# Causal attention in one kernel: scores held in step with the next item's maximum passes, two maxima DMAs for four, weighings whole in the first half of the items

## The edit

Four parts. (1) The plan holds back the scores of an item so that the share of its exponentials done does not run ahead of the share of the next item's passes made (less a lead, plus an allowance); two weights of the plan for the split of maxima and the arrival of the rows are changed too. (2) A weighing is planned as one piece in the items 0 to 15, whatever its width, and as before in the items 16 to 31. (3) The maxima of an item are placed by two DMAs of two rows each, for which VectorE writes the two fp16 parts in another column order. (4) The SyncE queue places an item's maxima before it waits for and issues a later item's query loads, where both fall on the same pass.

```diff
--- before.py
+++ after.py
@@ -51,7 +51,7 @@
 PROBS = 4
 Q_SLOTS = 8
 Q_LOAD = DMA * 6
-Q_USE = Q_LOAD + DMA * 4
+Q_USE = Q_LOAD + DMA * 2
 SCORE_BANKS = 3
 UNIT_SLOTS = 2
 REST_SLOTS = 2
@@ -77,7 +77,8 @@
     weigh_start = 130
     exp_start, exp_column, exp_least = 100, 0.85, 220
     max_start, max_column = 115, 1.04
-    split, rows = 1900, 3000
+    split, rows = 1500, 4000
+    lead, ahead = 6500, 2000
     take, invert, put = 710, 250, 710
     select, normalise = 650, 620
     add, project = 420, 1000
@@ -130,10 +131,26 @@
         def read_time(u):
             return W.add if u[0] is None else W.max_start + W.max_column * columns(u)
 
+        def in_pace(h):
+
+
+            n = steps[h // 2][0]
+            if n + 1 == N_ITEMS or to_make[n + 1] == 0:
+                return True
+            whole = sum(exp_time(s) for s in range(START[n], START[n + 1])) * J
+            done = sum(exp_time(s) for s in range(START[n], h // 2)) * J + (h % 2) * exp_time(h // 2) * 2
+            made_part = 1 - to_make[n + 1] / columns_of[n + 1]
+            return done <= made_part * max(whole - W.lead, 0) + W.ahead
+
         def at(times, index):
             if index < 0:
                 return 0.0
             return times[index] + W.notice if index < len(times) else NEVER
+
+        columns_of = {m: 0 for m in range(N_ITEMS)}
+        for u in passes:
+            columns_of[u[0]] += columns(u)
+        to_make = dict(columns_of)
 
         while True:
             now = free["pe"]
@@ -149,7 +166,7 @@
                 u = projections[0][1]
                 unit_at = max(now, projections[0][0], at(read, len(made) - UNIT_SLOTS), rested.get(u[1], NEVER))
             score_at = NEVER
-            if pair < 2 * N_STEPS:
+            if pair < 2 * N_STEPS and in_pace(pair):
                 score_at = max(now, at(exped, 2 * pair + 1 - SCORE_BANKS), rows.get(steps[pair // 2][0], NEVER))
             weigh_at, piece, whole = NEVER, 0.0, 0
             if step < N_STEPS and step < pair // 2:
@@ -158,7 +175,7 @@
                 if pos == 0 and n:
                     weigh_at = max(weigh_at, taken.get(n - 1, NEVER))
                 whole = width[step]
-                pieces = 2 if whole > 2 * P else 1
+                pieces = 2 if whole > 2 * P and n >= N_ITEMS // 2 else 1
                 piece = W.weigh_switch * in_row_tiles + W.weigh_start + 4 * W.score_column * whole / pieces
 
 
@@ -224,6 +241,7 @@
                     length = W.project
                 else:
                     passes.popleft()
+                    to_make[u[0]] -= columns(u)
                     length = max(W.row + W.score_column * columns(u) / 2, 60) + (W.mask if u[1] is None else 0)
                 free["pe"] = begin + length
                 made.append(begin + length + W.score_latency)
@@ -849,26 +867,24 @@
             def place_maxima(m):
                 sp.wait_ge(m_ready, m + 1)
                 for par in range(2):
-                    for part in range(2):
-                        row = par * HALF + SK + part
-                        base = (part * 2 + par) * 8
-                        sp.dma_start(q_st[row:row + 1, m % Q_SLOTS, :, :].rearrange("p r (t n) -> p (r t) n", t=NT),
-                                     mrows[base:base + 8, m % 2, :]).then_inc(q_in[m % Q_SLOTS], DMA)
+                    row = par * HALF + SK
+                    sp.dma_start(q_st[row:row + 2, m % Q_SLOTS, :, :].rearrange("p r (t n) -> p (r t) n", t=NT),
+                                 mrows[par * 16:par * 16 + 16, m % 2, :]).then_inc(q_in[m % Q_SLOTS], DMA)
 
             for c in range(2):
                 sp.wait_ge(kept.rest_out[c], DMA * NCH // 2)
             for p in range(N_PAIRS // 2, N_PAIRS // 2 + REST_SLOTS):
                 load_rest(p)
             for k, u in enumerate(UNITS):
+                if u[0] is None:
+                    store(k, u[1], u[2])
+                elif PLAN.last_unit[u[0]] == k:
+                    place_maxima(u[0])
                 for m in PLAN.queries_at.get(k, ()):
                     sp.wait_ge(s2_ready, START[m - Q_SLOTS + 1] * J)
                     load_q(sp, kept, parts_d, m)
                 for p in PLAN.rest_at.get(k, ()):
                     load_rest(p)
-                if u[0] is None:
-                    store(k, u[1], u[2])
-                elif PLAN.last_unit[u[0]] == k:
-                    place_maxima(u[0])
             for n in range(2):
                 sp.wait_ge(out_done[n], N_PAIRS // 4 * NT * DMA)
 
@@ -1022,9 +1038,11 @@
                 wait(dve, m_ready, m)
                 link(v.tensor_reduce(out=negmax[:, :], in_=maxes[:, 0:qc + 1, :].rearrange("p k c -> p c k"),
                                      axis=AX.X, op=ALU.max, negate=True))
-                link(v.tensor_scalar(mparts[:, 0:16], negmax[:, :], 1.0 / HI, None, ALU.mult))
-                link(v.scalar_tensor_tensor(mparts[:, 16:32], mparts[:, 0:16], -HI, negmax[:, :],
-                                            op0=ALU.mult, op1=ALU.add))
+                high, low = (mparts[:, :].rearrange("p (par part c) -> p par part c", par=2, part=2)[:, :, i, :]
+                             for i in range(2))
+                whole = negmax[:, :].rearrange("p (par c) -> p par c", par=2)
+                link(v.tensor_scalar(high, whole, 1.0 / HI, None, ALU.mult))
+                link(v.scalar_tensor_tensor(low, high, -HI, whole, op0=ALU.mult, op1=ALU.add))
                 assert done[0] == SPLIT_STEPS
                 if m >= 2:
                     dve.wait_ge(q_in[(m - 2) % Q_SLOTS], ((m - 2) // Q_SLOTS + 1) * Q_USE)
```

## The program it belongs to

```python
x = L0_attn_x                                   # (1, 4096, 256)
xn = layernorm(x)
q, k, v = split(xn @ w_qkv)                     # 16 heads of 16
scores = einsum('bhqd,bhkd->bhqk', q, k) / 4, causal
out = (softmax(scores) @ v) @ w_out
x = x + out + ffn(xn)                           # base, plus down, relu, up, conv of a chosen expert
```

## Where the time went without the edit

| | before |
|---|---|
| median of 3 runs | 1724.43 us (1722.64 to 1727.1) |
| the profiled execution: its own time, span | 1721.04 us, 1719.3 us |
| TensorE matmul busy | 1562.3 us (91%) |
| VectorE busy | 1399.6 us (81%) |
| ScalarE busy | 1220.3 us (71%) |
| VectorE maxima L1002, 1152 instructions | 1222.9 us |
| ScalarE exponentials L967, 2304 instructions | 1164.3 us |
| issue of one maxima DMA (L855), median of 128 | 635 ns |
| chain of waits, shares | PE 58%, DVE 21%, ACT 4%, SP queue 3% |

### One profiled run, no edit

The page is one execution under the profiler, slowest core; times in us unless marked ns, Lnnn a source line. Parts: engine busy times, 40 slices in busy tenths (PEclk is TensorE's granted clock), DMA queues, the critical chain, the costliest instruction groups (busy, mean ns, idle before and its releaser), DMA issues.

```text
span 1719.3 us, 35975 instructions
## 1 busy us (share of the span) xinstructions
PE 1562.3 (91%) x14514; PEld 542.4 (32%) x14514; DVE 1399.6 (81%) x1733; ACT 1220.3 (71%) x2448; POOL 102.0 (6%) x165
## 2 busy tenths in 40 slices
PE   5999878888889889899898989899999999999997
PEld 3556322222222223222232323232332323232333
DVE  6433678788889979898997989799899798988773
ACT  4430345656578679588686979699898898888775
POOL 0000111000000000000000000000000000000102
PEclk9999777989899889899898999899999999999999
DMA  4996100000000000000000000000000100000001
GB/s 130 193 212 161 57 10 6 6 6 6 6 6 1 6 6 2 6 6 1 6 1 6 2 6 2 6 2 6 26 7 6 31 2 19 19 18 14 26 14 39
DMA packets 50863, 46.65 MB, mean 27 GB/s; under 512 B 8454, under 2 KB 50312, under 8 KB 50696
## 3 DMA queue, kind: packets, MB, share of 16 engines
q1 hardware_dynamic: 49466, 43.22, 9.8%
q10 hardware_dynamic: 1234, 1.13, 0.2%
HBM read 27.28 MB, written 16.78 MB: 26 GB/s over the span
## 4 chain that ended last, share of the span: by engine, by line
PE 58%; DVE 21%; ACT 4%; SPq 3%; issue 2%; DMA 1%; POOL 0%; POOLq 0%; ACTq 0%
PE acc L928 26%; DVE maxes L1002 20%; PE s L911 14%; PE s L888 14%; ACT probs L967 4%; PE s L892 2%; PE s L901 2%; SPq L855 1%; SPq L342 1%; DMA q_st<-mrows 1%; DVE o_t L1038 0%; DVE mrows L1032 0%; POOL probs L985 0%; DVE negmax L1023 0%; DVE mparts L1025 0%
## 5 line engine op out<-in xcount | busy, mean ns | idle before, releaser
L967 ACT ACTIVATE probs<-s 128x512 f32<-128x512 f32 (+3 forms) x2304 | 1164.3, 559 | 357.9 <-PE s L911 320.9
L1002 DVE TENSOR_REDUCE maxes<-s 128x2 f32<-128x1024 f32 (+3 forms) x1152 | 1222.9, 1126 | 142.1 <-PE s L888 84.6
L928 PE MATMUL acc<-probs,v_sb 128*17 128x256 f32 (+2 forms) x8704 | 682.9, 399 | 0.7 <-POOL probs L985 0.4
L911 PE MATMUL s<-q_st,k_st 50*128 50x512 f16 (+3 forms) x2304 | 446.8, 380 | 80.5 <-ACT probs L967 37.8
L888 PE MATMUL s<-k_st,q_st 48*128 48x512 f16 (+3 forms) x2304 | 452.7, 387 | 46.2 <-DVE maxes L1002 40.6
L888 PEld LDWEIGHTS s<-k_st,q_st 48*128 48x128 f16 x2304 | 130.9, 94 | 441.2 <-issue 434.7
L928 PEld LDWEIGHTS acc<-probs,v_sb 128*17 128x17 f32 x8704 | 162.0, 98 | 276.1 <-issue 238.4
L911 PEld LDWEIGHTS s<-q_st,k_st 50*128 50x128 f16 x2304 | 112.1, 94 | 306.3 <-ACT probs L967 179.0
L985 POOL TENSOR_SCALAR_AFFINE_SELECT probs<-probs 128x512 f32<-128x512 f32 x128 | 81.2, 635 | 1418.2 <-ACT probs L967 1418.2
L892 PE MATMUL s<-mask,ident_b 128*128 128x128 bf16 x512 | 76.0, 232 | 0.0
L736 PE MATMUL qk_ps<-xnT,wqkv 128*128 128x512 f32 x128 | 62.4, 640 | 6.1 <-DVE stage L673 6.0
(11 more groups left out here) (80 smaller groups left out, 330.2 us busy)
## 6 DMA issues: line engine op xcount, KB each, us to landing
x_sb<-in_x SPq DMA_DIRECT2D x16, 512.0 KB, 4.6
qk_parts<-stage SPq DMA_DIRECT2D x32, 256.0 KB, 3.4
k_st<-qk_parts SPq DMA_DIRECT2D x48, 128.0 KB, 5.5
q_st<-qk_parts SPq DMA_DIRECT2D x192, 32.0 KB
rest_scratch<-x_sb SPq DMA_DIRECT2D x8, 512.0 KB, 2.9
rest<-rest_scratch SPq DMA_DIRECT2D x8, 512.0 KB, 4.0
out<-rest SPq DMA_DIRECT2D x32, 128.0 KB, 1.7
q_st<-mrows SPq DMA_DIRECT2D x128, 2.0 KB
```

Of the source, the lines that this page charges most:

```text
L911: mm(s2[:, (e + par) % SCORE_BANKS, q0:CH], k_at(SM, par, 2 * g + r, kc * CH + i * P, P), q_at(SM, par, n, r, q0, CH - q0), start=True, st ...
L928: last = mm(acc[32 * j:32 * j + VW, a:b], v_sb[:, kc * NT + i, g * J + j, :], probs[:, mu % PROBS, j, a:b], start=(pos == 0 and a == q0), ...
L967: nc.scalar.activation(probs[:, mu % PROBS, j, q0:CH], s2[:, e % SCORE_BANKS, q0:CH], ACT.Exp, scale=scale).then_inc(exp_done, 1)
L1002: v.tensor_reduce(out=dst, in_=s1[:, slot:slot + 2, 0:n], axis=AX.X, op=ALU.max).then_inc(s1_read, 1)
```

## Expected

TensorE and VectorE were taken as full within items, both running dry where items meet. Sum: 1724 - 30 (waits) - 10 (clock, dry engines) - 6 (whole weighings) + 10 (side effects) = 1688 us, range 1658 to 1722.

## Measured

The kernel now needs 0.75% less time.

The changed kernel takes 1711.93 us (median of 4 runs, 1707.77 to 1716.22) against 1724.87 us (1722.64 to 1727.1): ratio 0.9925, 95% interval 0.9897 to 0.9953, so 13 us faster. The prediction was 1688 us.

What follows compares the result with a forecast made beforehand.

Steps and rivals of the forecast that it cites:

- whole weighings: On TensorE, merged steps save a switch and a start, at most 51 us over 256 steps; 6 us counted as gain.
- side effects: Held-back scores fill fewer gaps, and whole weighings keep TensorE from feeding VectorE about 1 us at a time: 10 us lost.
- The waits for the maxima: Where items meet, TensorE waits 36.0 us for maxima of its own item; 30 us of this counted as gain.
- scores in step: Where items meet, scores in step keep exponentials to do until the next maxima lie ready; most of 36.0 us should go.
- the low clock and the dry engines around: Around the waits where items meet, the clock falls less and engines run dry less: 10 us gained.
- The price of one wait: Where items meet, two DMAs for four, with two issues of 635 ns less, shorten a remaining wait by about 1.3 us.
- starving by long weighings: Long weighings and held scores starve VectorE and TensorE, some 0.1 us per merged step; about 1740 us; chance of slower 0.13.
- No gain after 1260 us: After 1260 us TensorE is busy 194 of 200 us at full clock and nothing is taken from it: no gain.

## Looking back

### Why the prediction was right in direction and wrong in size

The main cause of the measured outcome: the change is two gains and a loss. The two DMA edits (maxima ahead of the query loads on SyncE's queue, two DMAs for four) and the held-back scores with the plan's two weights are worth 95 us together (with the weighings left in two pieces in all items the changed kernel takes 1632.56 us against 1727.62 us before), and the whole weighings in the first 16 items give 79 us of that back (1632.56 to 1711.93 us). 95 less 79 leaves about the 13 us measured; the rest is the 3 us by which before's median differs between the comparisons. The prediction had 1688 us: gains of 40 us, 6 us more for whole weighings, and 10 us off for side effects.

- **The waits for the maxima: size too small, and credited to the wrong edit.** The prediction took the waits of TensorE for the maxima rows, 36.0 us, counted 30 us of them as gained by scores in step, and added 10 us for the low clock and the dry engines around. The waits did go, but the DMA edits alone removed them (none is left from 220 to 1000 us) and gave 66 us (1661.5 us); without the holding back the changed kernel has none either. The mis-sized term is the 10 us: TensorE's own wait is only the last part of such a place. At 776 us of the kernel before, TensorE's wait was 3.85 us and ScalarE's 6.14 us; VectorE's idle time until a pass came fell from 61.7 to 18.7 us between 220 and 1000 us with the DMA edits alone. The granted clock tells the same: 0.88 at 460 to 660 us before, with waits of up to 3.9 us, and 1.00, its level of 2.4 GHz, in the same stretch of the changed kernel with two pieces in all items. At the place at 776 us it stood at 1.00 until TensorE had been idle for 3.85 us, and was 0.50, the level of 1.2 GHz, from 777 to 779 us, where a pair of scores took 0.64 us that takes 0.39 us at 1.00. The Trainium skill says in "TensorE: Matmul & The Clock Gate", section "HAM oscillation — how this bites in real kernels", that a wait for a DMA between bursts of matmuls lets the clock fall to half, so that the next burst starts slow; this trace agrees, with that 0.50.

- **What holding the scores back did.** With it the changed kernel is 23 us faster (1734.95 to 1711.93 us). The prediction said that exponentials would be left to do until the next maxima lie ready, and that is what shows: ScalarE's idle time from 220 to 1000 us fell from 243.8 to 218.7 us, its waits at every second item from some 13 us to 3.3 us or less after 300 us. By the marks of the items the gain lies in the first half alone. TensorE's wait for the maxima has no part in it, as it was gone already. Holding back alone on the kernel before was not tried.

- **The price of one wait was read off the wrong part of the queue.** The prediction gave the two DMAs about 1.3 us for each wait and nothing to the fourth edit, the order on SyncE's queue. The chain shows six query loads, 2.64 us of issue, ahead of the maxima DMAs of that item. With only that order changed the kernel took 1679.63 us, 46 us less, the largest gain of a single edit that was tried. Two DMAs for four gave about 18 us more. The 1.3 us fits: with the order changed and four DMAs left, the longest remaining wait was 1.4 us, and with two DMAs none was left. From the start of the fourth issue to the landing it took 1.71 us, of which the issue is 0.64 us. The Trainium skill, "DMA: Bandwidth & Descriptors", section "Anatomy of one DMA — SWDGE (gpsimd) path", gives some 2.0 us of fixed cost whatever the size, for DMAs issued by GpSimd; for SyncE's queue the trace has the 1.71 us instead, issue included, for 2 KB.

- **Whole weighings: the step that failed.** The prediction said that a merged step saves up to 0.20 us of TensorE, that VectorE is full inside an item so that only 6 us show, and that long blocks and held-back scores cost 10 us together. A saving is there: a whole weighing holds TensorE 0.99 us (820.97 to 821.96), two pieces that stand apart 2 x 0.59 us (as 820.61 to 821.20), 0.19 us less per step and at most 49 us in 256 steps. The loss is 79 us net of it, 0.31 us for each of the 256 merged steps; so the step that failed is the 10 us that the prediction set against the gain, with the 6 us for the saving, a net loss of 4 us where 79 were measured. The prediction's own rival, starving by long weighings, named the mechanism and priced it at 0.1 us a step, a third of what it is. It even had the reason in hand: TensorE and VectorE both full inside an item. Behind a block of 0.99 us and the pass after it, the new scores came 0.52 us after ScalarE had finished the two exponentials that it had, 1.08 us of work. Then TensorE waited for ScalarE and VectorE in turn. The granted clock fell with it, to 0.92 from 220 to 1000 us against 0.96 with two pieces; by an estimate from these two means that is at most some 31 us of the 79.

- **It is the length of the block.** With the order of TensorE's work kept as planned for pieces and only the two pieces done together where the second stood, the kernel took 1694.89 us, 62 us more than in pieces. The remaining 17 us were not taken apart. By the ends of items 0 and 15 only 9 us remain (801.9 against 810.8 us), the rest lies outside these items; the other order that the plan finds when it counts whole weighings would fit the 9 us, but that was only argued. Nor was it tried whether a fourth bank for scores would take the cost away.

- **No gain after 1260 us: nearly right.** From the end of item 18 (at 1247 us before) to that of item 31 the kernel before takes 461.9 us and the changed one 458.0 us, by the same marks in the trace. Of the 17.5 us that the second half gained, 12.0 lie between the ends of items 15 and 17, where the kernel before still had a wait of 3.8 us for the maxima (at 1098 us); with the DMA edits alone 7.8 of the 12.0 us were gained there.

- **The sum.** That 1711.93 us came out near 1688 us, and on the side that was forecast, is luck: the two errors went opposite ways, gains of 95 us forecast as 40, a loss of 79 us (74 by the marks of items 0 and 15) forecast as 4 net.

### What to carry to other kernels

Before instructions are merged to save start-up time on one engine, compare the length of the merged block with the work that the other engines have in their buffers: here at most 0.19 us saved per step ended in 0.31 us lost, as 0.99 us of block with a pass behind it met 1.08 us of buffered exponentials, and ScalarE stood for 0.52 us. When a small DMA ends a wait, follow the chain back through the queue that issues it: what stands ahead of it there may cost more than the DMA. Count a stall by the idle time of all engines that it starves and not by the wait of the one that it ends on.

### What the runs showed that was not expected

- Order alone on a queue that moves hardly any data (4 GB/s at 460 to 660 us) was worth 46 us, 2.7% of the kernel.
- The edits do not simply add: whole weighings cost 55 us on the kernel before and 79 us on the changed kernel. With the DMA edits and without the holding back it is 73 us (1661.5 to 1734.95 us), the plan's two weights included. Between the ends of items 0 and 15 these three are 57, 74 and 81 us, so the block costs more once the waits for the maxima are gone; whether the holding back changes its price is not shown.
- In the changed kernel the clock fell less than before (0.95 against 0.88 at 460 to 660 us) though TensorE had more idle time, 32.6 against 19.3 us: TensorE's waits there were 71 of at most 0.9 us, and before 35, three of them for the maxima DMA and of up to 3.9 us. Whole weighings did not do that: without the holding back the clock is 0.89 there, and with whole weighings alone 0.87.
